# A layer norm's last product and addition in two parts, and gathers that wait for one part each

## The edit

The t axis is cut into 0 to 5 and 6 to 13. VectorE's product and GpSimd's addition at the end of each layer norm of the four layers become two instructions each, the addition of a part waiting for the product of that part. The count of `x_new` doubles. The next layer's gathers of a stream wait for the first part at their start, and for the second part from the first gather on that reads a t of 6 or more. What reads X after the last layer waits for both parts.

```diff
+    HALVES = (slice(0, 6), slice(6, T2))
...
             def x_ready(l, k):
                 if l:
-                    wait(x_new, (l - 1) * STREAMS + k + 1)
+                    wait(x_new, 2 * ((l - 1) * STREAMS + k) + 1)
...
                     wait(xg_out, base + max(n - 1, 0))
+                    if l and n * TJ[g] + tj(l, n) > HALVES[1].start:
+                        wait(x_new, 2 * ((l - 1) * STREAMS + k) + 2)
                     for m in range(tj(l, n)):
...
             for k in range(STREAMS):
-                wait(x_new, (L - 1) * STREAMS + k + 1)
+                wait(x_new, 2 * ((L - 1) * STREAMS + k) + 2)
                 turn(L, k, SJ)
...
-                pool.wait_ge(normed, n + 1)
-                pool.tensor_tensor(X[:, k, :, :], X[:, k, :, :], row(gain + 1), ALU.add).then_inc(x_new, 1)
+                for h in range(2):
+                    ts = HALVES[h]
+                    pool.wait_ge(normed, 2 * n + h + 1)
+                    pool.tensor_tensor(X[:, k, ts, :], X[:, k, ts, :], row(gain + 1)[:, ts, :], ALU.add).then_inc(x_new, 1)
...
                 dve.wait_ge(gained, n + 1)
-                dve.tensor_tensor(X[:, k, :, :], X[:, k, :, :], each(k, 3), ALU.mult).then_inc(normed, 1)
+                for ts in HALVES:
+                    dve.tensor_tensor(X[:, k, ts, :], X[:, k, ts, :], each(k, 3)[:, ts, :], ALU.mult).then_inc(normed, 1)
```

## What the kernel has to compute

```python
def _gat(x, w_qkv, a_w, src, dst):
    qkv = jnp.einsum('btjc,oc->btjo', x, w_qkv).reshape(Bx, Tx, J, H, 3 * A)
    q, k, v = jnp.split(qkv, 3, axis=-1)
    z = jax.nn.softplus(q[:, :, src] + k[:, :, dst])
    s = jnp.einsum('bteha,a->bteh', z, a_w[0])
    s = jnp.exp(s - s.max(axis=2, keepdims=True))
    sigma = jnp.full((Bx, Tx, J, H), 1e-10, x.dtype).at[:, :, src].add(s)
    attn = s / sigma[:, :, src]
    v1, v2 = jnp.split(v, 2, axis=-1)
    msg = attn[..., None] * v2[:, :, dst]
    agg = jnp.zeros((Bx, Tx, J, H, dh), x.dtype).at[:, :, src].add(msg)
    return x + ((1.0 - BETA) * v1 + BETA * agg).reshape(Bx, Tx, J, Cx)
...
for w, a, g, b, e in layers:
    xc = _ln(_gat(xc, w, a, e[0], e[1]), g, b)
    outs.append(xc[:, :, :-N_ADD])
y = jnp.concatenate(outs, axis=-1)
return _ln(y @ proj_w.T + proj_b, gp, bp)
```

## The kernel as it stood

| | us |
|---|---|
| median of 3 runs | 896.0 (829.96 to 902.48) |
| the profiled execution | 832.35 |
| its span, slowest core (of 813.5 to 829.5) | 829.5 |
| TensorE busy | 668.0 (81%) |
| VectorE busy | 543.9 (66%) |
| ScalarE busy | 343.2 (41%) |
| GpSimd busy | 284.5 (34%) |
| gathers L1331, TensorE, 448 of them | 48.3 busy, 28.6 idle before |
| product L1641, VectorE, 8 of them | 1.09 each (median) |
| addition L1536, GpSimd, 8 of them | 2.07 each (median) |

### Profiler output for the unedited kernel

The page is one execution under the profiler, slowest core; times in us unless marked ns, Lnnn a source line. Parts: engine busy times, 40 slices in busy tenths (PEclk is TensorE's granted clock), DMA queues, the critical chain, the costliest instruction groups (busy, mean ns, idle before and its releaser), DMA issues. The chain is left out here.

```text
span 829.5 us, 15422 instructions; the slowest of 8 cores (813.5 to 829.5 us)
## 1 busy us (share of the span) xinstructions
PE 668.0 (81%) x6291; PEld 353.7 (43%) x6291; DVE 543.9 (66%) x883; ACT 343.2 (41%) x741; POOL 284.5 (34%) x188
## 2 busy tenths in 40 slices
PE   8999999999998887999684477689867768884374
PEld 3543333343336665776542353233334323333363
DVE  3356666666567776899928654965684586488626
ACT  2225444445455357666323344066223216622114
POOL 5026766675682003889900000230050041013200
PEclk7569999999998999999996789999978879996599
DMA  3200000000000000000000000000000000000001
GB/s 67 62 21 1 2 1 1 2 1 1 2 1 1 2 2 2 2 3 4 2 2 0 1 0 1 0 2 1 1 0 1 0 1 1 0 1 0 2 2 39
DMA packets 14494, 4.85 MB, mean 6 GB/s; under 512 B 12632, under 2 KB 14425, under 8 KB 14425
## 3 DMA queue, kind: packets, MB, share of 16 engines
q1 hardware_dynamic: 13981, 3.67, 2.1%
q10 hardware_dynamic: 444, 0.21, 0.1%
HBM read 3.07 MB, written 0.80 MB: 5 GB/s over the span
## 5 line engine op out<-in xcount | busy, mean ns | idle before, releaser
L400 DVE TENSOR_REDUCE nl_part<-nl_banks 112x1 f32<-112x448 f32 x196 | 111.7, 618 | 77.4 <-PE nl_banks L213 76.8
L465 POOL TENSOR_TENSOR nl_added<-nl_added,nl_probs 128x448 f32<-128x448 f32 x112 | 127.1, 1135 | 43.5 <-DVE nl_nmax_cols L414 25.0
L371 ACT ACTIVATE nl_probs<-nl_banks 128x448 f32<-128x448 f32 (+1 forms) x175 | 85.8, 541 | 90.9 <-PE nl_banks L264 90.7
L213 PE MATMUL nl_banks<-nl_phi,nl_theta 32*112 32x448 f32 x392 | 114.5, 655 | 1.5 <-DVE nl_part L400 1.5
L1531 POOL TENSOR_TENSOR nodes<-tokens,gat_rows 128x896 f32<-128x896 f32 x8 | 16.6, 2080 | 256.0 <-DVE tokens L1613 256.0
L255 PE MATMUL nl_banks<-nl_theta,nl_phi 32*128 32x448 f32 (+1 forms) x350 | 92.4, 585 | 0.0
L976 POOL TENSOR_TENSOR nodes<-tri_area,tri_v2s 128x1792 f32<-128x1792 f32 x20 | 79.7, 4020 | 16.8 <-ACT tri_area L814 8.9
L976 DVE TENSOR_TENSOR tri_area<-tri_area,tri_banks 128x1792 f32<-128x1792 f32 x36 | 71.1, 2013 | 3.4 <-ACT tri_banks L880 3.2
L1331 PE MATMUL gat_banks<-gat_gather,nodes 128*64 128x98 f32 (+1 forms) x448 | 48.3, 370 | 28.6 <-POOL nodes L1536 14.5
L1331 PEld LDWEIGHTS gat_banks<-gat_gather,nodes 128*64 128x64 f32 x448 | 29.8, 169 | 56.5 <-issue 29.3
L1343 PE MATMUL gat_banks<-gat_xg,gat_wqk 128*128 128x480 f32 (+2 forms) x80 | 44.3, 646 | 11.8 <-DVE gat_xg L1562 11.8
(11 more groups left out here) (240 smaller groups left out, 1205.5 us busy)
## 6 DMA issues: line engine op xcount, KB each, us to landing
out_dram<-fft_Y SPq DMA_DIRECT2D x8, 98.0 KB
gat_wvp<-in_graph_wvp_dram SPq DMA_DIRECT2D x2, 192.0 KB
nl_x_in<-in_x_dram SPq DMA_DIRECT2D x1, 320.0 KB
nl_x_in<-in_x_dram SPq DMA_DIRECT2D x1, 304.0 KB
nl_x_in<-in_x_dram SPq DMA_DIRECT2D x2, 128.0 KB, 4.1
gat_wqk<-in_graph_wqk_dram SPq DMA_DIRECT2D x1, 256.0 KB
fft_tab<-in_dft_dram SPq DMA_DIRECT2D x1, 146.0 KB, 2.3
tri_wo<-in_L_conv_Wo_dram SPq DMA_DIRECT2D x8, 8.0 KB
```

The lines of the kernel that those rows point to most:

```text
L213: mm = pe.matmul(bank[0:TT, 0:NQ], projected[THETA][r:r + D, q:q + TT], projected[PHI][r:r + D, kc * NQ:(kc + 1) * NQ], start=True, stop=True)
L371: act.activation(probs[0:KT[m], i % PROBS, :], ps[0:KT[m], S_BANKS[i % 4], 0:NQ], ACT.Exp).then_inc(probs_ready, 1)
L400: dve.tensor_reduce(part[:, t, kc:kc + 1], ps[0:TT, BANK[n], 0:NQ], AX.X, ALU.max).then_inc(dve_out, 1)
L465: pool.tensor_tensor(to, probs[:, tile_of(c, 0) % PROBS, :] if m == 1 else to, probs[:, tile_of(c, m) % PROBS, :], ALU.add).then_inc(adds_ ...
```

## On the chip

The edit saved 1.2% of the run time.

| | before | after |
|---|---|---|
| median of 6 runs, us | 830.83 (822.16 to 902.48) | 818.83 (811.73 to 822.56) |
| ratio of the times, 95% interval | | 0.9876 [0.9826, 0.9925] |
| span of the slowest core in the profiled execution | 829.5 | 820.7 |
| GpSimd busy, slowest core | 284.5 | 292.2 |
| first gather to the start of the last centring L1613/L1619, mean of 8 cores | 287.1 | 278.9 |

The kernel became 1.24% faster, about 10.3 us of 830.8 (6.2 to 14.5 by the interval), where 2.8 us were forecast by the sum of its terms. The ratio leaves out the executions in which one die ran slower, which the medians and spreads of all runs contain; one of them is the 902.48.

A forecast was written before the change was run, and what follows sets the result against it. Handovers were taken as bound by VectorE's in-order stream, not the gathers. Gains of 2.0 and 1.3 us less 0.5 us gave 2.8 off 829.96, so 827.2; predicted 827.5 us, range 823 to 900.

The forecast's parts named there:

- the stall: Layer handovers: VectorE's 128x896 addition L1691 takes 2.53 us against 1.09, seeming to stand until GpSimd's 2.07 us addition ends.
- within 2% of before: Whole kernel: time within 2% of before, chance 0.98; faster or slower by over 2%, 0.01 each.
- The early start for stream 0 at the first handover: First handover: gathers starting about 1.7 us earlier remove a TensorE wait not on the path, worth nothing by itself.
- The third layer's gathers: Third layer, stream 1: gathers on the path start near 624.6 in place of 626.1, gaining 1.3 us.
- the size of the stall: Four handovers: VectorE may get in between GpSimd's two instructions, saving up to 1.0 us; counted 0.5 each, 2.0 us.
- VectorE's added instructions: Ends of the layer norms: eight more VectorE instructions at about 0.1 us, some 0.5 us of them on the path.
- The strongest way to a slower kernel: Split product: second VectorE part stands 0.9 us behind GpSimd's first addition, eight times, less 1.3 us; time about 836 us.

## Looking back

### Why the prediction was wrong

**The main cause.** A handover is the place where stream 1's sums of one layer are done and the next layer's gathers begin. At each of the four, VectorE's addition y + X over 128x896 stood behind GpSimd's addition of the bias row: 2.53 us where 1.09 is its own time. With GpSimd's addition in two instructions and started earlier it takes 1.23 us. That is 1.30 us four times, 5.2 us of VectorE's time; from the start of this addition to VectorE's next product the four handovers took 50.1 us together and take 45.3. The fourth, which leads out of the last layer, shows the stall bare: 8.45 us before and 7.15 after. Taking away the early start of the gathers, but not the cut, kept the kernel at 818.9 us (0.9899 of before, the full change 0.9876). Putting 1.23 us back on VectorE at each handover took all of the gain away (1.005), and more of the graph stage than was put in: 9.1 us for 4.9. Cutting only GpSimd's instruction, with VectorE's left as they were, brought the addition from 2.53 to 1.46 us and the four handovers to 45.2 us.

Yet that last kernel was not measurably faster (0.9987), and the stall explains some 5 of the 8.2 us by which the graph stage got shorter, not all of them. The rest is the third layer's earlier gathers and TensorE's clock, told below.

**What was right.** The time stayed within 2% of before. The early start for stream 0 at the first handover was held to be worth nothing by itself, since VectorE was behind with the other stream: in the changed kernel the gathers end at 533.07 and VectorE copies at 534.49, and with the gathers held back for both parts VectorE reached its next product no later (12.68 us after the addition's start, 12.87 in the changed kernel). The stall was named as what counts: the addition took 2.53 us beside GpSimd's and 1.09 alone. The Trainium skill, SBUF — State Buffer, section "Who interferes with whom", says that a VectorE instruction with two SBUF inputs contends with a GpSimd instruction that reads SBUF, and that issue order decides which of them blocks. The trace agrees, with those two numbers and with the split product's second part, which had started before GpSimd's first part: it ran in 0.68 us, and GpSimd's took 1.37, against 0.99 where VectorE's product was over before it began.

**The third layer's gathers.** The forecast took 1.3 us for stream 1, whose gathers wait for its addition. This came. They ended 1.55 us earlier, counted from the product, and the VectorE instruction that waits for their result came 6.66 us after the product where it was 8.18 before, and 8.00 with the gathers held back for both parts.

**The step that failed first: the size of the stall.** "I can't tell who gets in first, so I count 0.5 us each" was half of a best case of 1.0 us. It was 1.30 us: VectorE got in between every time, and GpSimd also had started 0.5 us earlier, so that VectorE waited for 0.1 us, and for 0.4 with its product whole. Both halves show apart: the cut of GpSimd's instruction alone gave 1.08 us, the cut product the further 0.22. Four times the difference of 0.8 us are 3.2 us.

**VectorE's added instructions.** 0.5 us on the path were counted; eight products in two parts cost 0.07 us each (1.16 against 1.09), 0.6 us in all.

**A term that was missing: the granted clock.** The forecast kept every matmul's time fixed. But the same 1,052 matmuls of the graph stage kept TensorE of core 0 busy for 9.5 us less, with 46 us at 1.2 GHz in place of 66 (means of 8 cores). One fall of the clock late in the second layer costs 1.6 us on core 0 of the kernel before (8.91 against 7.33 us for the same matmuls), and it is absent after. In one execution of the changed kernel two cores ran alike until the clock of one fell in the fourth layer, and that one lost 1.63 us. So the price of a fall is shown. That 1.9 us of the gain come from falls which the changed kernel lacks is read by taking the other terms off: 8.2 less 4.8 at the handovers and 1.5 at the third layer's gathers. Some 0.6 of it are two cores of the kernel before that had a slower first layer, where nothing was edited.

How much of this belongs to the edit and how much is luck is open, and much speaks for luck. The graph stage without its four handovers took 237.0 us before and takes 233.6 in the changed kernel; 1.5 of these 3.4 are the third layer's gathers. In three other kernels in which most or all of the stall was gone it took 237.5, 239.7 and 239.4 us. The last of them is the changed kernel with eight extra products at each handover to keep TensorE busy: it ran at 0.9978 of before, and its trace shows falls in the second and fourth layer that the changed kernel doesn't have on most of its cores. The same products in the kernel before cut the half-speed time from 66 to 44.5 us and the handovers by 4.2 us with the stall in place, and new falls took 3.1 us of that back.

**The other side.** The strongest way to a slower kernel was that the product's second part would stand for 0.9 us behind GpSimd's first. It didn't: VectorE had begun it before GpSimd's instruction, and GpSimd stood instead.

**The range.** Its low end, 823 us, lay some 4 us under the sum of 827.2 (the 827.5 put down differs from this sum by 0.3 without a reason). The measured 818.83 lies outside, since both the stalls and the clock brought more; its upper end, 900, was given to a spread of the runs, and was not needed.

### What to carry to other kernels

Compare an instruction's duration with another of the same form: 2.53 against 1.09 us was the larger part of this case, and busy time hides it. Where VectorE stands behind a long GpSimd instruction, cut that instruction, so that VectorE gets in between; then see what waits for its end, because GpSimd is pushed back in turn (here from 2.07 to 3.46 us) and work behind it can become the new limit. A saved microsecond on the path also moves later matmuls against the falls of TensorE's clock. Here two kernels that had lost most or all of the stall were not measurably faster for it, so a forecast of a few microseconds needs a margin of some 3 us each way (an estimate from the six kernels with an edit, whose graph stage outside the handovers took from 3.4 us less to 3.1 more than before). And judge an edit at its own place in the trace, from one instruction to the next that every version has, before judging it by the whole time.

### What the runs showed of the hardware

- VectorE gets in between two GpSimd instructions that are both ready. Its addition, issued while the first runs, ends 1.23 us after its start, and GpSimd's second instruction takes 2.12 us instead of 1.27 (core 0 of the changed kernel, the same form undisturbed). The Trainium skill, SBUF — State Buffer, "Who interferes with whom", says that the port pair which the two engines share is an exclusive lock; the trace agrees for each single instruction, and VectorE's turn came between two of them.
- Two VectorE instructions stand differently beside GpSimd's product over 128x896. A tensor_scalar over 128x14, begun while that product runs, takes 0.92 us (changed kernel), and 0.17 us begun after its end (the kernel whose gathers wait for both parts). A reduction over 128x896 takes 1.09 us beside GpSimd's product (changed kernel) and 1.09 with GpSimd idle (L1607 in the kernel before).
- The price of TensorE's half speed is not its length. In the kernel before, eight extra products at each handover removed 22 us of it and gave 1.1 us of the graph stage: 4.2 us at the handovers, less 3.1 elsewhere, where new falls came. A single fall in a working part cost 1.6 us, between kernels and between two cores of one execution alike. Before the fall in the second layer TensorE had done the same work with the same gaps, 1.67 us and 0.46 us, in the kernel that had the fall and in the changed one, which had none.
